# Output projections of the next batch set between the adapters and the feed-forward of a batch

## The diff under test

Only two tables change. From step 19 on, the output projections of batch b+1 stand ahead of the feed-forward of batch b and not behind it; both halves of an output projection now end in one step (22 and 30). The transposes h and y, the adapters a and the feed-forward f of batches 1 and 2 move by up to two steps, and so do two loads of the input rows (x_tok). No product is added or taken out; step 37, the part behind the steps, is as before.

```diff
--- before.py
+++ after.py
@@ -51,12 +51,11 @@
     0: "q10.0 q10.1 | q10.2 q10.3", 1: "q11.0 q11.1 | q11.2 q11.3", 2: "q12.0 q12.1 | q12.2", 3: "q12.3 |",
     5: "q20.0 q20.1 | q20.2", 6: "q20.3 q21.0 | q21.1", 7: "q21.2 q21.3 | q22.0", 8: "q22.1 | q22.2", 9: "q22.3 |",
     11: "q30.0 q30.1 | q30.2", 12: "q30.3 q31.0 | q31.1", 13: "q31.2 q31.3 | w00.0", 14: "w00.1 w00.2 | w00.3",
-    15: "w01.0 w01.1 | w01.2", 16: "y00 w01.3 q32.0 | q32.1", 17: "q32.2 | q32.3", 18: "y01 a00.0 | a00.1",
-    19: "a00.2 a00.3 | f00.0", 20: "f00.1 f00.2 | f01.0", 21: "f01.1 | f01.2", 22: "h00 | f00.3", 23: "h01 | f01.3 w10.0",
-    24: "w10.1 w10.2 | w10.3", 25: "w11.0 w11.1 | w11.2", 26: "y10 w11.3 |", 27: "a10.0 | a10.1", 28: "y11 | w20.0 w20.1",
-    29: "a10.2 a10.3 | w20.2", 30: "w20.3 | w21.0 w21.1", 31: "w21.2 w21.3 | f10.0", 32: "h10 f10.1 f10.2 | f10.3",
-    33: "h11 f11.0 y20 f11.1 |", 34: "y21 f11.2 f11.3 |", 35: "a20.0 a20.1 a20.2 a20.3 w30.0 w30.1 |",
-    36: "w30.2 w31.0 w31.1 w31.2 |",
+    15: "w01.0 w01.1 | w01.2", 16: "y00 w01.3 q32.0 | q32.1", 17: "q32.2 | q32.3", 18: "y01 a00.0 | a00.1", 19: "a00.2 a00.3 | w10.0", 20: "w10.1 | w10.2", 21: "w11.0 w11.1 | w11.2",
+    22: "h00 w10.3 | w11.3", 23: "h01 | f00.0 f00.1", 24: "f00.2 f00.3 | f01.0", 25: "y10 f01.1 f01.2 | f01.3",
+    26: "y11 a10.0 | a10.1", 27: "a10.2 a10.3 | w20.0", 28: "w20.1 | w20.2", 29: "w21.0 w21.1 | w21.2",
+    30: "h10 w20.3 | w21.3", 31: "h11 | f10.0 f10.1", 32: "f10.2 f10.3 f11.0 |", 33: "y20 f11.1 f11.2 f11.3 |",
+    34: "y21 a20.0 a20.1 |", 35: "a20.2 a20.3 w30.0 w30.1 |", 36: "w30.2 w31.0 w31.1 w31.2 |",
     37: "w30.3 w31.3 f20.0 f20.1 f20.2 h20 f21.0 y30 f20.3 h21 a30.0 a30.1 y31 f21.1 a30.2 a30.3 f21.2 f21.3 "
         "f30.0 f30.1 f30.2 f30.3 f31.0 f31.1 f31.2 f31.3 h30 h31 |",
 }
@@ -64,7 +63,7 @@
 FILL_STEP = {1: 5, 2: 11, 3: 20}
 CHUNK_STEP = (1, 2, 4, 5, 6, 7, 8, 10, 11, 12)
 KINDS = {"q": "qkv", "w": "wo", "y": "yT", "a": "adapt", "f": "ffn", "h": "hT"}
-X_TOK_STEP = (11, 20, 28, 33)
+X_TOK_STEP = (11, 19, 25, 33)
 
 
 def build(nc, xT, x, wqkv, wo, wb, ag, bw, bbase, bthr, tab, out):
```

## The computation

```python
qkv = einsum('bsd,od->bso', x, w_qkv)            # then split, rope on q and k
p   = softmax(causal(q @ k.T * scale)); o = p @ v
x   = layernorm(x + einsum('bso,do->bsd', o, w_o))         # "wo", y
base = einsum('bsd,od->bso', x, W_base) + b_base           # "ffn"
gate = softmax(x @ W_gate.T); thr = sigmoid(x @ W_thr + b_thr) * 0.125
w = relu(gate - thr); w = w / sum(w)                       # a sum of 0 is taken as 1
h = einsum('nd,erd->ner', x, A_w)                          # "adapt"
moe = einsum('ner,ne,eor->no', h, w, B_w) * 2.0            # "hT" feeds this
out = layernorm(x + base + moe)
```

## The kernel as it stood

| what | value |
|---|---|
| time, median of 3 runs | 258.81 us (258.81 to 260.74) |
| the profiled execution: time, span | 258.05 us, 256.2 us |
| TensorE (PE) busy | 220.3 us, 86% |
| VectorE (DVE) busy | 170.6 us, 67% |
| ScalarE (ACT) busy | 122.1 us, 48% |
| GpSimd (POOL) busy | 126.4 us, 49% |
| granted TensorE clock, mean of the span | 0.978 |
| chain that ended last, by engine | PE 53%, DVE 17%, POOL 9%, ACT 9%, issue 6%, DMA 4% |

### Its profile

The page is one execution under the profiler, slowest core; times in us unless marked ns, Lnnn a source line. Parts: engine busy times, 40 slices in busy tenths (PEclk is TensorE's granted clock), DMA queues, the critical chain, the costliest instruction groups (busy, mean ns, idle before and its releaser), DMA issues.

```text
span 256.2 us, 5298 instructions
## 1 busy us (share of the span) xinstructions
PE 220.3 (86%) x2058; PEld 167.0 (65%) x2058; DVE 170.6 (67%) x349; ACT 122.1 (48%) x239; POOL 126.4 (49%) x188
## 2 busy tenths in 40 slices
PE   6998499799799997969899899977998798978950
PEld 6998499677586784648676556555764456657830
DVE  7754338667788876848687877877678625465452
ACT  5553123765579654553655335544364335313322
POOL 4013026874789937876574343636526248123322
PEclk9999889999999999999999999999999989999996
DMA  6725901146720661000023901102000201100103
GB/s 224 270 61 153 256 6 36 50 117 190 212 86 6 198 187 50 1 1 3 5 83 79 229 6 42 44 1 85 1 5 0 84 3 41 41 0 3 41 0 123
DMA packets 14680, 19.36 MB, mean 76 GB/s; under 512 B 2496, under 2 KB 7872, under 8 KB 14656
## 3 DMA queue, kind: packets, MB, share of 16 engines
q1 hardware_dynamic: 14224, 18.84, 24.9%
q10 hardware_dynamic: 432, 0.20, 0.4%
HBM read 8.93 MB, written 2.10 MB: 43 GB/s over the span
## 4 chain that ended last, share of the span: by engine, by line
PE 53%; DVE 17%; POOL 9%; ACT 9%; issue 6%; DMA 4%; SPq 1%; ACTq 1%; POOLq 0%; DVEq 0%
PE acc L372 9%; PE o_ps L505 8%; PE acc L374 7%; PE acc L373 7%; PE score L463 6%; PE score L466 4%; PE st L485 3%; DMA x_tok<-in_wqkv 2%; DVE neg_max L822 2%; PE st L483 2%; DVE roped_cos L807 2%; POOL qk L1095 2%; POOL qk L1089 2%; DVE o_turn L839 2%; PE turn L521 2%
## 5 line engine op out<-in xcount | busy, mean ns | idle before, releaser
L822 DVE TENSOR_REDUCE neg_max<-score 128x2 f32<-128x512 f32 (+1 forms) x96 | 62.6, 679 | 34.4 <-PE score L466 34.2
L622 ACT ACTIVATE prob<-st 128x512 f32<-128x512 f32 x96 | 53.7, 594 | 52.6 <-PE st L485 50.3
L1109 POOL TENSOR_SCALAR_AFFINE_SELECT prob<-prob 128x512 f32<-128x512 f32 x64 | 40.9, 645 | 43.4 <-ACT prob L622 42.6
L463 PE MATMUL score<-k_aug,q_aug 96*128 96x128 bf16 (+1 forms) x256 | 44.4, 249 | 6.1 <-DMA k_aug<-part 4.8
L466 PE MATMUL score<-mask_b,ident_b 128*128 128x128 bf16 x256 | 42.2, 221 | 0.0
L463 PEld LDWEIGHTS score<-k_aug,q_aug 96*128 96x128 bf16 x256 | 25.2, 99 | 14.8 <-DMA k_aug<-part 5.4
L505 PE MATMUL o_ps<-prob,v_one 128*32 128x128 f32 (+1 forms) x512 | 28.1, 337 | 1.5 <-DVE o_turn L839 0.9
L466 PEld LDWEIGHTS score<-mask_b,ident_b 128*128 128x128 bf16 x256 | 25.3, 99 | 3.3
L372 PE MATMUL acc<-xT_hi,wq_hi 128*128 128x256 f32 x76 | 23.6, 311 | 1.4 <-DVE roped_cos L807 1.4
L505 PEld LDWEIGHTS o_ps<-prob,v_one 128*32 128x32 f32 x512 | 13.9, 110 | 15.5 <-issue 10.4
L373 PE MATMUL acc<-xT_lo,wq_hi 128*128 128x256 f32 x76 | 21.8, 286 | 0.0
(11 more groups left out here) (196 smaller groups left out, 511.7 us busy)
## 6 DMA issues: line engine op xcount, KB each, us to landing
q_aug<-part SPq DMA_DIRECT2D x21, 256.0 KB, 3.4
xT_raw<-in_xT SPq DMA_DIRECT2D x4, 512.0 KB, 4.6
x_tok<-in_x SPq DMA_DIRECT2D x4, 512.0 KB, 3.6
k_aug<-part SPq DMA_DIRECT2D x21, 64.0 KB, 3.0
raw<-in_wo SPq DMA_DIRECT2D x4, 256.0 KB, 3.5
raw<-in_wb SPq DMA_DIRECT2D x4, 256.0 KB, 3.8
out<-raw SPq DMA_DIRECT2D x4, 256.0 KB, 2.2
out<-xT_raw SPq DMA_DIRECT2D x4, 256.0 KB, 2.0
```

The source lines that it names most:

```text
L463: pe.matmul(score[use % 2][:, i * width:(i + 1) * width], q[0:ROWS, R * g + r, t * P:(t + 1) * P], k[0:ROWS, g, 0:width], start=True, stop ...
L622: act.activation(prob[:, i, n * 512:(n + 1) * 512], st[use % 2][:, :], ACT.Exp, scale=SCALE).then_inc(exp_done, 1)
L822: dve.tensor_reduce(neg_max[:, n % 2, at:at + heads, t], score[use % 2][:, :].rearrange("p (h k) -> p h k", h=heads), AX.X, ALU.max, negat ...
L1109: pool.affine_select(out=v, in_=v, compare_op=ALU.is_ge, fill=0.0, base=0, pattern=[[0, R], [1, P]], channel_multiplier=-1).then_inc(maske ...
```

## Timing with the edit

New time over old: 0.9873, so faster.

| | before | after |
|---|---|---|
| time, median of 6 runs each | 258.81 us (257.05 to 260.74) | 255.45 us (254.52 to 255.88) |
| ratio, with its 95% interval | | 0.9873 (0.9833 to 0.9913) |
| profiled execution: time, span | 258.05 us, 256.2 us | 255.07 us, 253.2 us |

The kernel became 1.3% faster. One remark on the change: the order of the tasks differs for batch 0 only. The feed-forward of batch 1 stood behind the output projections of batch 2 before, too; there the turns and adapters moved by steps.

What follows compares the result with a forecast made beforehand. TensorE was taken as the bound between steps 18 and 32. Gains of 5.3 us less 1.3 us of new waits gave 4.0 us net, all on the path: 254.8 us, between 252.0 and 257.6.

Steps and rivals of the forecast that it cites:

- wait for the weighted adapters of batch 0: TensorE's wait in the last feed-forward quarter of batch 0, for adapters turned and split by VectorE: 0.46 us should vanish.
- the same of batch 1: TensorE's wait in the last feed-forward quarter of batch 1, for its turned and split adapters: 1.13 us should vanish.
- light steps 26 to 28: Steps where VectorE fell behind with output projection moments; more TensorE work there should remove 0.61 us at the scores.
- one turn behind the turn of the maxima: A turn that followed the turn of the maxima in its step moves to a step without one, saving 0.68 us.
- clock behind the wait of batch 1: Clock of 0.85 over 10 us behind the 1.13 us wait; most of about 1.5 us lost should come back.
- wait ahead of the last output projection: Wait of 1.42 us late in the kernel; batch 1's feed-forward ending a step earlier should shorten it by about 0.9 us.
- new waits: About 1.3 us lost: VectorE's two sets of moments in steps 22 and 30, GpSimd's two biases in step 33.
- The forecast's way to a slower kernel: Doubled moments delay steps 23 and 31 over 1 us each, clock falls: 262 us; over 1% slower had chance 0.07.

## Review

### Why the prediction was right

The forecast was 254.8 us; measured were 255.45, against 258.81 before. The sum behind it, term by term, against TensorE's idle times and clock in the traces, in us:

| term | forecast | measured |
|---|---|---|
| wait for the weighted adapters of batch 0 | 0.46 | 0.46 |
| the same of batch 1 | 1.13 | 1.13 |
| light steps 26 to 28 | 0.61 | 1.66 |
| one turn behind the turn of the maxima | 0.68 | 0.68 |
| clock behind the wait of batch 1 | 1.5 | 1.7 |
| wait ahead of the last output projection | 0.9 | 0.2 |
| new waits | -1.3 | -2.0 |
| net | 4.0 | 3.8 |

The waits that go and the clock were seen rightly. That the net came out so near is in part luck: the errors in the light steps, in the last wait and in the new waits, 0.7 to 1.05 us each, nearly cancel. The changed part became 4.30 us shorter, so some 0.5 us are in no term.

**The main cause** is that a wait of TensorE for the weighted adapters of batch 1, and a fall of its clock behind it, are gone. Before, the transposes of the weighted adapters stood in the step of the last quarter of that feed-forward; TensorE waited 1.13 us at 201.67 us, and from 203 to 209 us the granted clock was 0.76, 0.50 and 0.89 per 2 us (0.50 is 1.2 GHz, 1.00 is 2.4), 1.7 us of full clock. In the changed kernel the transposes stand two steps earlier, there is no such wait, and the clock is 1.00. With that quarter alone put one step later, in the old table, wait and low clock went too, and the steps up to the start of step 34, with the same work, took 78.88 us and not 80.88. So this is 2.0 us, net of a new wait of 0.70 us for a PSUM bank, of the 4.30 us that the changed part became shorter (97.83 to 93.53 us): the largest single part. It is shown by the traces; the times do not show it by itself, since that kernel lost it again (below). The Trainium skill, "TensorE: Matmul & The Clock Gate", Part 1, has these two states of the clock, the low one after idle time; the trace agrees on the levels, with 0.50 from 205 to 207 us, though no idle time of the changed part ahead of it was longer than 1.13 us.

**In the traces the new order itself pays nothing; it makes room.** With the output projections of batch 1 ahead of the feed-forward of batch 0 and all else in its old steps, the changed part took 97.75 us against 97.83: the wait of 0.46 us for the weighted adapters of batch 0 and 0.47 and 0.61 us at the scores were gone, waits of 0.62 us for a bank and 0.71 us at the scores were new, and the wait of 1.13 us with the low clock behind it was still there. (The time of that kernel was 0.5% below the one before, ratio 0.9949, 0.9911 to 0.9986; the changed part does not show it, and its cause stays open.) Only the adapters and turns of batch 1, which can stand up to two steps earlier once their output projection is done earlier, bring the gain: with them, but the end of the last feed-forward of batch 1 and the adapters of batch 2 in their old steps, it took 94.65 us, 3.1 us less. Of these, some 2 us are the wait and the clock; the rest no run took apart (in the trace waits of 0.58 us in step 27 and 0.68 us at a turn are gone too, and one of 1.16 us is new).

**The light steps 26 to 28**: the forecast took 0.61 us for VectorE's lag there. The waits of 0.58, 0.47 and 0.61 us are all gone after, so this term was sized too small, by about 1 us. The reason given, more work for TensorE there, fits neither of the two waits at the scores (0.47 and 0.61 us): they went with the new order of batch 0 alone, with TensorE's work in their steps 27 and 28 as it was; what had left is VectorE's moments of an output projection. The 0.58 us stayed and went only when the adapters came into step 26.

**The new waits were sized too small**: the forecast had 1.3 us and named two sets of moments in one step on VectorE and two biases on GpSimd as the cause. Measured are 0.62, 0.71 and 0.68 us, 2.0 us together. With the halves of an output projection set in two steps only the 0.71 us at the scores went, and the changed part took 94.39 us, 0.86 us more than in the changed kernel, since another wait for a bank came, of 1.02 us. The two others are waits for a PSUM bank, which VectorE empties behind the first two maxima of the step in which the next product opens it. That cause was missed. The forecast's way to a slower kernel, over a microsecond at the scores twice and a low clock behind it, did not come: one score waited 0.71 us, and the clock stayed at 1.00.

**The wait ahead of the last output projection** was to shrink by 0.9 us, and shrank by 0.2 (1.42 to 1.22). What failed there was to read the gain off the wait: TensorE comes there earlier, too, so the wait stays while its end moves forward. The copy of the adapters, which the forecast rightly put on the way into it, comes 87.88 us after step 19 and not 92.08. What the earlier feed-forward and adapters of the last steps are worth was measured by putting these alone back: the changed part took 94.65 us, 1.12 us more, and the time was 255.86 us, ratio 0.9902 (0.9863 to 0.9941). The wait ahead of the last output projection was no longer then (1.07 us); instead TensorE waited 1.16 us for an exponential earlier on, a wait that neither kernel has, and the copy of the adapters came 1.03 us later. So some 1.1 us would be lost without these steps, near the 0.9 us of the forecast, but not as a shorter wait; it is no term to be added to the others in the table.

**Where a part of the gain went**: the sum on the path was to be 4.0 us; the changed part is 4.30 us shorter in the traces, the medians differ by 3.36. Ahead of the change the same program reached step 19 at 127.4 to 130.2 us in eight traces, in no order that the changes explain, for which the forecast had no term. How often the clock fell behind the 1.13 us wait in the runs without a trace is not known; it did in both traces that have that wait, and stayed at 1.00 in both in which a wait of 0.70 us stood in its place.

**A gain on TensorE counts only if the chain behind it moves with it.** With the last quarter of the feed-forward put one step later in the old table the 2.0 us were lost again: that quarter's normalisation then stood ahead of the last exponential, the wait ahead of the last output projection was 2.62 us, the clock was 0.50 for 3 us behind it, and the time was that of before (ratio 1.0001, 0.9965 to 1.0037).

### What to carry to other kernels

Where TensorE is the bound and its work is fixed, look for the product whose operand is made in the same step: here moving the maker two steps earlier took away the wait and the low clock behind it, and a reordering that only makes room for this can be worth it though it pays nothing itself. Before a wait is counted as a gain, follow the last chain past it: the time won is how much earlier its end comes, not how much shorter it gets. And when a product opens a bank, look at what stands ahead of the read that empties it on the other engine.

### What the runs showed of the hardware

The clock falls behind waits that look harmless. Before, TensorE was busy 1.87 us of the 3 from 200 to 203 us, and the clock then fell to 0.50; with waits of 0.70 and 0.53 us in place of 1.13 and 0.53 it stayed at 1.00. It also stayed there behind a wait of 1.02 us, with the halves of the output projections set apart. The same idle time does not always bring the fall: behind 1.94 us in step 16 the clock was 0.55 for 3 us in one run, and behind 1.91 us in the same place it was 1.00 in another, which made 1.3 us of difference in a program that is the same there; of eight traces it fell there in two. The Trainium skill, "TensorE: Matmul & The Clock Gate", Part 1, says that the monitor runs free of the kernel, so that the point of the change differs from run to run; that would fit these traces, but no run here shows that it is the reason.
